# Half of the second tile's key rows fetched behind its stores, its queries at the begin of a turn, the other half of the keys behind the weights

### Which function is being tuned?

```python
h = _layernorm(x) * (1 + ca) + sa
q, k, v = jnp.split(h @ W_qkv, 3, axis=-1)               # 16 heads of 16
attn = q @ k.T / sqrt(16) + slopes * (j - i) + causal_mask
y = softmax(attn) @ v
x = x + ga * (y @ W_o)
```

### What was edited?

Slots 0 to 5 are turn 0, 6 to 11 turn 1, 12 to 17 turn 2, 18 to 23 turn 3, and turn 4 starts at 24. The bias rows of tile 1's keys become a step of their own, `alibi`, in slot 0. The first three `gather k` of tile 1 (the keys of its heads 0 to 7) move from slots 5 and 6 to slots 0 and 1, ahead of `rows 1`. The last three move from slots 10 and 11 to 18, 19 and 20, behind the loads of weights. The `gather q` that is issued in turns 1, 2 and 3 moves from the fifth slot of the turn to its first.

```diff
 LOADS = [(0, ("rows", 0, 0)), (0, ("store", 1, 0)), (0, ("store", 1, 1)), (0, ("store", 1, 2)), (0, ("store", 1, 3)),
-         (4, ("rows", 1, 0)), (5, ("gather k", 1, 0)), (5, ("gather k", 1, 1)), (6, ("gather k", 1, 2)),
-         (10, ("rows", 2, 0)), (10, ("gather k", 1, 3)), (11, ("gather k", 1, 4)), (11, ("gather k", 1, 5)),
+         (0, ("alibi", 1, 0)), (0, ("gather k", 1, 0)), (1, ("gather k", 1, 1)), (1, ("gather k", 1, 2)), (4, ("rows", 1, 0)),
+         (10, ("rows", 2, 0)), (18, ("gather k", 1, 3)), (19, ("gather k", 1, 4)), (20, ("gather k", 1, 5)),
...
-            if x == 4 and turn and turn - 1 + GROUPS < TURNS:
+            if x == (0 if turn < GROUPS else 4) and turn and turn - 1 + GROUPS < TURNS:
                 steps.append(("gather q", (turn - 1) // GROUPS + 1, (turn - 1) % GROUPS))
...
+                elif name == "alibi":
+                    alibi_rows(n)
...
                 elif name == "gather k":
-                    if n and a == 0:
+                    if n > 1 and a == 0:
                         alibi_rows(n)
```

### What does the profiler show before the change?

One profiled execution on the slowest core, in us unless ns is written; L12 is line 12 of the kernel. 1 busy time (PEld: TensorE's weight loads), 2 busy tenths in 40 slices (PEclk: granted clock), 3 DMA queues, 4 the chain that ended last, 5 costly groups with the idle time before them and its releaser, 6 DMA issues.

```text
span 641.0 us, 13992 instructions
## 1 busy us (share of the span) xinstructions
PE 585.5 (91%) x5424; PEld 285.8 (45%) x5424; DVE 419.6 (65%) x679; ACT 371.4 (58%) x790; POOL 89.0 (14%) x157
## 2 busy tenths in 40 slices
PE   7888759999999988899999999999999999999877
PEld 4435424645354443443443444434444434443444
DVE  2557836788656678788787787776677777710235
ACT  1013422466556644377687686687676776778532
POOL 1000000202112130012001101101120011112142
PEclk8869968999999989799999999999999999999979
DMA  5795363531543401010010010010000000000100
GB/s 190 203 172 154 65 142 112 158 91 36 152 131 73 85 8 31 2 44 1 14 34 1 16 32 1 14 33 2 21 26 3 18 2 18 2 18 2 36 7 33
DMA packets 22911, 34.99 MB, mean 55 GB/s; under 512 B 3800, under 2 KB 10840, under 8 KB 22712
## 3 DMA queue, kind: packets, MB, share of 16 engines
q1 hardware_dynamic: 20940, 31.73, 18.4%
q10 hardware_dynamic: 1908, 2.38, 2.0%
HBM read 23.34 MB, written 11.80 MB: 55 GB/s over the span
## 4 chain that ended last, share of the span: by engine, by line
PE 75%; DVE 13%; ACT 4%; issue 3%; POOL 2%; DMA 2%; SPq 1%; ACTq 1%; DVEq 0%; POOLq 0%
PE bank L1179 20%; PE bank L1159 13%; PE bank L1132 10%; DVE part_max L932 9%; PE bank L1093 6%; PE bank L1239 4%; PE bank L1257 4%; PE bank L1154 3%; PE bank L1128 2%; PE bank L1103 2%; ACT probs L796 2%; PE bank L1213 2%; PE bank L1229 1%; PE bank L1250 1%; DMA qaug<-shift_rows 1%
## 5 line engine op out<-in xcount | busy, mean ns | idle before, releaser
L932 DVE TENSOR_REDUCE part_max<-bank 128x2 f32<-128x1024 f32 (+3 forms) x307 | 321.2, 1071 | 100.5 <-PE bank L1132 98.4
L796 ACT ACTIVATE probs<-bank 128x512 f32<-128x512 f32 (+1 forms) x576 | 297.2, 573 | 103.7 <-PE bank L1159 89.0
L1179 PE MATMUL bank<-probs,vt 128*17 128x256 f32 (+1 forms) x2432 | 174.9, 365 | 3.2 <-ACT yT_sb L819 3.1
L1132 PE MATMUL bank<-kaug,qaug 52*128 52x512 f32 (+3 forms) x640 | 131.9, 416 | 18.8 <-DMA qaug<-qk_parts 10.0
L1159 PE MATMUL bank<-qaug,kaug 54*128 54x512 f32 (+3 forms) x640 | 145.2, 455 | 1.1 <-DVE part_max L932 0.3
L1159 PEld LDWEIGHTS bank<-qaug,kaug 54*128 54x128 f32 x640 | 61.3, 186 | 69.4 <-issue 39.0
L1132 PEld LDWEIGHTS bank<-kaug,qaug 52*128 52x128 f32 x640 | 63.9, 190 | 32.5 <-issue 15.0
L1179 PEld LDWEIGHTS bank<-probs,vt 128*17 128x17 f32 x2432 | 42.2, 95 | 74.8 <-issue 54.8
L1128 PE MATMUL bank<-halves_sb 64*128 64x128 bf16 x512 | 37.6, 224 | 10.8 <-DVE part_max L932 7.8
L1093 PE MATMUL bank<-hT,wqkv_sb 128*128 128x512 f32 x64 | 38.4, 740 | 1.7 <-ACT hT L771 1.7
L1154 PE MATMUL bank<-halves_sb 64*128 64x128 bf16 x512 | 37.0, 223 | 2.7 <-DVE part_max L932 1.5
(11 more groups left out here) (135 smaller groups left out, 448.0 us busy)
## 6 DMA issues: line engine op xcount, KB each, us to landing
qk_parts<-stage SPq DMA_DIRECT2D x16, 512.0 KB, 4.3
kaug<-qk_parts SPq DMA_DIRECT2D x42, 128.0 KB, 4.4
qaug<-qk_parts SPq DMA_DIRECT2D x72, 64.0 KB
work_sb<-x SPq DMA_DIRECT2D x14, 128.0 KB, 2.2
out<-work_sb SPq DMA_DIRECT2D x14, 128.0 KB, 1.7
xin<-x SPq DMA_DIRECT2D x3, 512.0 KB, 4.7
vt<-wmod SPq DMA_DIRECT2D x2, 512.0 KB, 3.6
wqkv_sb<-wqkv SPq DMA_DIRECT2D x1, 768.0 KB, 8.3
```

What stands on the lines that cost most here:

```text
L796: act.activation(probs[:, at + par, 0:w], bank[:, BANK["scores", m + par, 0], 0:w], ACT.Exp, scale=SCALE).then_inc(exp_done, 1)
L932: ins = dve.tensor_reduce(part_max[:, n % 2, :, SUBS * pr + s, c], bank[:, first:first + 2, 0:w], AX.X, ALU.max)
L1132: ins = pe.matmul(scan_bank(r, par)[:, 0:w], qaug[rows, 2 * g + pr, TOK * s:TOK * (s + 1)], kaug[rows, 2 * g + pr, TILE * c:TILE * c + w], ...
L1179: ins = pe.matmul(bank[32 * hh:32 * hh + VC, ACC, query:query + w], vt[:, kb, GROUP * g + hh, :], probs[:, GROUP * (chunk % RING_CHUNKS) + ...
```

### How fast was the old version?

| what | value |
|---|---|
| time, median of three runs | 639.68 us (638.67 to 640.77) |
| the profiled execution: its own time | 642.84 us |
| its span | 641.0 us |
| PE busy | 585.5 us (91%) |
| DVE busy | 419.6 us (65%) |
| ACT busy | 371.4 us (58%) |
| mean granted TensorE clock | 0.957 |

### What was expected?

TensorE, busy 91% of the span, was taken as the bound. Hole 10 us plus clock 1.5, less about 2 for shift rows and 1 for VectorE, left 8.5 us saved: 631.2 us, range 627.5 to 635.5.

### What happened to the run time?

Faster: a run takes 0.71% less time than it did.

| | before | after |
|---|---|---|
| median time | 638.67 us (11 executions, 635.33 to 645.19) | 634.47 us (11 executions, 628.72 to 636.35) |
| ratio after to before | | 0.9929, 95% interval 0.9901 to 0.9957 |
| profiled execution: its time, its span | 642.84 us, 641.0 us | 632.22 us, 630.4 us |
| mean granted TensorE clock in it | 0.957 | 0.968 |
| PE busy | 585.5 us (91%) | 582.5 us (92%) |

The account below looks back on a forecast made before the run.

Parts of the forecast that it names:

- The hole would be given back whole, 10 us: TensorE's idle 9.96 us between the scans at 77.67 and 88.11 us, awaiting tile 1's queries, would vanish, giving 10 us.
- The queries were late because their issue waited for turn 2's shift rows: SyncE reached the queries only at 82.71 us, after turn 2's shift rows took 6.95 us landing behind key transfers.
- Turn 1's shift rows would meet the early keys and cost about 2 us: Turn 1's shift rows, issued near 65 us, would meet early keys and may delay that turn's first scores about 2 us.
- About 1.5 us would come back from the clock: Scan matmuls right behind the hole took 0.80 us against 0.48 before it; without the hole about 1.5 us returns.
- VectorE would make TensorE wait about 1 us where the hole had hidden its work: VectorE, busy until 81.4 us with the next tile's norm, would make TensorE wait about 1 us.
- The later keys have slack: The other half of tile 1's keys isn't wanted before turn 4, so fetching it later has slack.
- the forecast's way to a slower kernel: Turn 1's shift rows held up about 7 us, turn 4's jammed as much by weights and later keys: 642 us.

### Why was the prediction right in its direction and saw twice the gain?

The main cause of the measured outcome: SyncE issues tile 1's queries at 70.8 us instead of 82.1 us, since they no longer stand behind the wait for turn 2's shift rows, and TensorE's idle stretch of 9.96 us (the hole) in front of the scan that needs them is gone. The kernel took 634.47 us against 638.67 us, a ratio of 0.9929 (0.9901 to 0.9957), so 4.5 us are saved. With the move of the queries alone the kernel took 635.62 us against 639.69 us, a ratio of 0.9931 (0.9899 to 0.9962): that move gives all of the gain that can be measured, though 6.06 us of the hole remain. With everything but that move it took 635.93 us, a ratio of 0.9958 (0.9924 to 0.9992). The forecast was 631.2 us, 8.5 us saved, in a range of 627.5 to 635.5. The median lies in that range by 1 us, with some luck: the forecast was worked out from 639.68 us, and with the 4.5 us that were really saved that gives 635.2 us, 0.3 us inside.

- **The hole would be given back whole, 10 us.** Right. The wait for the queries is gone from the trace after the change, and they had landed by 77 us, before the kernel could want them at 78. It takes both the earlier queries and the earlier keys: with the queries alone moved TensorE still waits 6.06 us for them, behind ten transfers of bias rows and keys.
- **The queries were late because their issue waited for turn 2's shift rows (the small transfer that gates a turn), held up by the keys.** Right. In the kernel before those shift rows took 6.95 us to land; with the queries alone moved they are issued at 73.84 us instead of 82.07, and the hole shrinks by 3.9 us.
- **Turn 1's shift rows would meet the early keys and cost about 2 us.** Right in place and size: they took 5.31 us to land instead of 1.93 us (the landing where the keys stay behind them), and TensorE waited 2.37 us. The Trainium skill, DMA: Bandwidth & Descriptors, section Issuing engines are not separate DMA queues, says that transfers issued from different engines run on the same DMA engines and interleave; the trace agrees, as the shift rows are issued by ScalarE and the keys by SyncE, and the small transfer took 5.31 us beside the large ones.
- **About 1.5 us would come back from the clock.** This is the step that failed. It took the low clock of the kernel before for a companion of the hole that would go with it, and gave the new wait no low clock of its own. But behind the new wait of 2.37 us the granted clock was 0.50 (1.2 GHz) from 70.9 to 84.6 us, nearly all of it over work; before, 6.7 of 10.2 us at half clock fell into the hole and cost nothing. From tile 1's value projection to the gate columns of the adaptive norm, work that both kernels have, TensorE was busy 37.32 us before and 41.09 us after: instead of 1.5 us less it took 3.77 us more for the same matmuls. With three matmuls put into the new wait, so that TensorE wasn't idle in it, the profiled execution kept a clock of 1.00 through that stretch. Without the three it was then busy 35.96 us, 1.36 us less than before and 5.13 us less than after: the 1.5 us were a fair price of the old low clock, and the new one was left out. The Trainium skill, TensorE: Matmul & The Clock Gate, section Part 1, says that "the default state is throttled, and activity releases the throttle". The filled wait, with its clock of 1.00, agrees with it; behind the unfilled one, though, TensorE was busy for 13.5 us at half clock before the clock rose, so here activity didn't release it soon.
- **VectorE would make TensorE wait about 1 us where the hole had hidden its work.** Not with the whole change: apart from the hole and the new wait TensorE was idle 3.01 us before and 2.22 us after, 0.79 us less, as at half clock it was itself the slower. With the filled wait and full clock these waits were 4.55 us, 1.54 us more than before, most of it for VectorE. So the 1 us and the lost clock don't simply add up: the slow TensorE hid it.
- **The later keys have slack.** Right: no wait for them in the trace, and none for turn 4's shift rows, which the forecast's way to a slower kernel wanted.

The sum as measured in the profiled executions, over that stretch of work: 9.96 us of hole, less 2.37 us of new wait, less 3.77 us of slower matmuls, plus 0.79 us of other idle time, is 4.61 us, which is what was won there (50.29 less 45.68). The forecast had 10, less 2, plus 1.5, less 1. With the filled wait and full clock it is 9.96, less 2.80 for the filling matmuls, plus 1.36, less 1.54: 6.98 us (50.29 less 43.31), close to the forecast's terms. That kernel's profiled execution was no faster as a whole, as its clock fell for 3.4 us at two later places, and its twelve executions gave a ratio of 0.9936 (0.9898 to 0.9975); so the low clock explains where the forecast's time went, but filling the wait isn't shown to give it back.

That the wait brings the low clock is seen in more than one profile: in the four with a wait of 1.68 to 2.76 us for shift rows the clock was 0.50 within 2 us of its end, in the four without one it was 1.00 from 65 to 75 us. Outside the stretch the two profiled executions differ by 6 us more in favour of the change. That goes with 20.4 us of low clock before and 3.4 us after in parts that the change doesn't touch, and it isn't in the ratio.

The early keys are the part whose worth stays open. With the queries moved and the first keys left behind turn 1's shift rows the kernel took 632.55 us (ratio 0.9938, 0.9903 to 0.9973), as fast as the whole change within what can be measured: they close 5.5 to 6 us of hole and bring a wait of 2.4 us and half clock over busy work. An arrangement that sends the keys early without meeting any turn's shift rows isn't among the runs; with the bias rows sent ahead of tile 1's stores it was turn 0's shift rows that took 10.01 us, TensorE waited 2.16 us for them, and the time was the same (ratio 0.993, 0.9896 to 0.9964).

### What carries over to other kernels?

When a queue's order is changed to close a hole, look first at which wait in that queue stands ahead of the late transfer: here moving one step ahead of one wait gave the whole gain as far as the times can tell, and the rest of the change traded one wait for another. Before pricing a closed hole, ask which part of the low clock around it fell on idle time; that part was free and gives nothing back, and a shorter idle stretch in front of dense work can cost more per microsecond than the long one did: here 2.37 us of wait came with 3.77 us of slower matmuls. Before moving bulk transfers, look which small transfer that gates a stage comes next, from whichever engine: here turn 1's took 5.31 us behind them and 1.93 us without.

### What did the runs show of the hardware?

- Idle stretches of about 2 us of TensorE were followed by long stretches at half clock: 2.37 us in the whole change (low from 70.9 to 84.6 us), 2.16 us with the bias rows first (59.8 to 73.4 us), 1.68 us with only the queries put back (69.9 to 90.3 us), and 2.76 us with the second half of the keys put back (73.4 to 87.3 us, in an execution whose clock had been low at 63.4 us already). Longer ones came with less: 9.96 us in the kernel before with 10.2 us, of which 6.7 fell into the idle stretch itself, and 6.06 us with the queries alone moved with 6.8 us. And the clock also fell with no idle stretch ahead, at 105 us in the kernel before.
- The same kernel gets different amounts of low clock from one execution to the next, which is most of its spread: eleven executions of the change lie at a mean clock of 0.957 to 0.970 and at 628.72 to 636.35 us. A profile of each kernel is one draw of that, so a stretch between two fixed pieces of work tells more than the span.
- A small transfer pays for the bulk transfers ahead of it. The 8 KB of a turn's shift rows took 1.93 us with nothing ahead, 5.31 us behind the bias rows (two of 64 KB and two of 32) and six key transfers of 128 KB, and 6.95 us in the kernel before, right behind ten such transfers. With the bias rows issued ahead of turn 0's shift rows these took 10.01 us, and SyncE's stores, which wait for them, went 4.8 us later than in the whole change (58.00 against 53.22 us).
- At the same full DMA share the stores of 512 KB moved 381 GB/s (56 to 59 us of the whole change) and the bias rows and keys 124 GB/s (63 to 66 us). Which of these two is the slow one isn't separated.
